# First experts: token numbers as whole numbers in the rows, result transfers that take their offsets from the row slots, and row slots freed by landed results

### What is the reference?

```python
x = x + L0_conv(_ln_c(x))
t = _to_tokens(x)                                  # 16384 tokens of 128 channels
t = t + _L0_ffn_ref(_ln_t(t), W_router, W1, b1, W2, b2)   # the first experts
x = _from_tokens(t, x)
x = x + L1_conv(_ln_c(x))
t = _to_tokens(x)
t = t + _L1_ffn_ref(_ln_t(t), ...)
x = _from_tokens(t, x)

def _L0_ffn_ref(x, W_router, W1, b1, W2, b2):      # 8 experts, hidden size 512, top 2
    logits = x_flat @ W_router
    topk_p, topk_i = top_k(softmax(logits), 2)
    topk_p = topk_p / topk_p.sum(-1)
    combine = (one_hot(topk_i, E) * topk_p[..., None]).sum(1)
    for e in range(E):
        out = out + combine[:, e:e + 1] * (relu(x_flat @ W1[e] + b1[e]) @ W2[e] + b2[e])
```

### Which lines change?

The token number is written into the row as a whole number (u32) instead of a float. The result transfer takes its offsets from the row slot, so VectorE's copy of the token numbers into a tile of their own goes away. Since a slot is now read until the result has been sent, SyncE waits for `result_free` (the result of that slot has landed) instead of `out_ready` (the result of that slot has been formed) before it loads over it. The rows past the last tile are now the all-empty rows at the start of the scattered rows, whose token number is out of bounds; the table that tells where rows lie loses two steps. In the tail VectorE waits for those rows and signals, where it wrote out-of-bounds token numbers.

```diff
-RING, OUTS, LANDINGS = 8, 8, 4
+RING, LANDINGS = 8, 4
+OUTS = RING
...
-            pool.memset(env.zero[:, ROW - 1:ROW], float(TOKENS)).then_inc(zeroed, 1)
+            pool.memset(env.zero[:, ROW - 1:ROW].bitcast(U32), TOKENS).then_inc(zeroed, 1)
...
                 row = sp.value_load(env.row_table[0:1, bass.ds(i, 1)], min_val=0, max_val=(PAIRS + 1) * REGION - SLOT)
-                sp.wait_ge(out_ready, i + 1)
+                sp.wait_ge(result_free, i + 1)
                 sp.dma_start(rows[:, k, :], env.xg[bass.ds(row, SLOT), :]).then_inc(landed[k % (RING // 2)], 16)
...
             wait_apart(pool, out_ready, j * OUTS + k + RING + 1, env.passed)
-            pool.indirect_dma_start(env.yt, bass.IndirectOffsetOnAxis(ap=token[:, k:k + 1], axis=0), result[:, k, :], None,
+            pool.indirect_dma_start(env.yt, bass.IndirectOffsetOnAxis(ap=rows[:, k, C + 2:C + 3].bitcast(U32), axis=0), result[:, k, :], None,
                                     bounds_check=TOKENS - 1, oob_is_err=False).then_inc(stored[k % LANDINGS], 16)
             if k >= 2:
                 pool.wait_ge(stored[(k - 2) % LANDINGS], j * (16 * OUTS // LANDINGS) + 16 * ((k - 2) // LANDINGS + 1))
                 pool.sem_inc(result_free, 1)
...
-        pool.sem_inc(result_free, OUTS)
         for k in range(LANDINGS):
             pool.wait_ge(stored[k], groups * (16 * OUTS // LANDINGS))
+        pool.sem_inc(result_free, OUTS)
...
             out = bass.ds(i % OUTS, 1)
-            dve.tensor_copy(token[:, out], gate(i, 2))
             dve.scalar_tensor_tensor(result[:, out, :].rearrange("p k c -> p (k c)"), y[1], gate(i, 1), part[:, :], ALU.mult, ALU.add)\
                .then_inc(out_ready, 1)
+        dve.wait_ge(out_ready, total + RING)
         for k in range(OUTS - 1):
             i = total + k
-            dve.wait_ge(result_free, i + 1)
-            dve.tensor_scalar(token[:, bass.ds(i % OUTS, 1)], env.lane, 0.0, float(TOKENS), ALU.mult, ALU.add).then_inc(out_ready, 1)
+            dve.wait_ge(rows_ready, i + 1)
+            dve.sem_inc(out_ready, 1)
...
-                    act.activation(span_rows(c)[:, :, C + 2], env.token_no[:, slots_of(c)], ACT.Copy)
+                    act.activation(span_rows(c)[:, :, C + 2].bitcast(U32), env.token_no[:, slots_of(c)], ACT.Copy)
...
-            dve.tensor_scalar(env.totals[:, 1:2], total[0:1, :], float(RING + 1), None, ALU.add)
+            dve.tensor_scalar(env.totals[:, 1:2], total[0:1, :], float(2 * RING - 2), None, ALU.add)
...
-            link(dve.tensor_scalar(table[:, :], table[:, :], -float(REGION), None, ALU.add))
             link(dve.tensor_scalar(table_f[:, :], table_f[:, :], total, None, ALU.is_lt))
-            link(dve.tensor_tensor(table[:, :], table[:, :], table_f[:, :], ALU.mult))
-            dve.tensor_scalar(table[:, :], table[:, :], float(REGION), None, ALU.add).then_inc(counted, 1)
+            dve.tensor_tensor(table[:, :], table[:, :], table_f[:, :], ALU.mult).then_inc(counted, 1)
```

More of the change, by code:

```diff
@@ L410, in experts0 @@
     hh, hl = ([view(H0, F16) for e in range(2)] for n in ("hh", "hl"))
-    part, result, token = view(C), view(OUTS * C).rearrange("p (k c) -> p k c", k=OUTS), view(OUTS, U32)
+    part, result = view(C), view(OUTS * C).rearrange("p (k c) -> p k c", k=OUTS)
     hidden = [[env.psum[e][:, h * HALF:h * HALF + H0 // 2] for h in range(2)] for e in range(2)]
```

### What did one profiled run look like?

The page is one execution under the profiler, slowest core; times in us unless marked ns, Lnnn a source line. Parts: engine busy times, 40 slices in busy tenths (PEclk is TensorE's granted clock), DMA queues, the critical chain, the costliest instruction groups (busy, mean ns, idle before and its releaser), DMA issues. The chain is left out here.

```text
span 1328.5 us, 34996 instructions
## 1 busy us (share of the span) xinstructions
PE 1094.2 (82%) x9969; PEld 738.6 (56%) x9970; DVE 893.7 (67%) x2118; ACT 779.5 (59%) x2043; POOL 544.7 (41%) x422
## 2 busy tenths in 40 slices
PE   6869797886517899999999999937999999954698
PEld 2324354444307899999999999913444444412454
DVE  3653455774645677777777777725999999972577
ACT  5855576976604566666666666616666666612365
POOL 0000016655572232333333323243899999991000
PEclk9979998998757999999999999969999999985599
DMA  6200012221112211111111111121345554443000
GB/s 199 64 1 0 2 48 94 90 97 41 36 55 59 75 49 42 46 45 46 43 44 40 38 36 41 37 80 32 76 100 126 126 121 116 95 95 112 1 1 33
DMA packets 65435, 82.54 MB, mean 62 GB/s; under 512 B 10497, under 2 KB 51085, under 8 KB 65216
## 3 DMA queue, kind: packets, MB, share of 16 engines
q1 hardware_dynamic: 51776, 47.47, 12.3%
q0 software_dynamic: 13568, 33.78, 10.6%
HBM read 37.12 MB, written 28.88 MB: 50 GB/s over the span
## 5 line engine op out<-in xcount | busy, mean ns | idle before, releaser
L555 ACT ACTIVATE Y<-ps 128x256 f16<-128x256 f32 x584 | 216.1, 383 | 139.7 <-PE ps L512 85.1
L592 DVE SCALAR_TENSOR_TENSOR Y<-ps,Y 128x256 f16<-128x256 f32 x584 | 243.0, 422 | 78.9 <-ACT Y L555 63.9
L455 POOL DMA_INDIRECT expert_out<-Y x152 | 149.4, 983 | 327.7 <-DVE Y L611 311.4
L492 PE MATMUL ps<-Y,weights 128*128 128x128 f16 x1168 | 215.0, 221 | 9.0 <-DVE Y L592 6.8
L493 PE MATMUL ps<-Y,weights 128*128 128x128 f16 x1168 | 214.3, 221 | 0.0
L496 PE MATMUL ps<-Y,weights 128*128 128x128 f16 x1168 | 214.3, 221 | 0.0
L510 PE MATMUL ps<-weights,Y 128*128 128x128 f16 x1160 | 210.7, 220 | 2.9
L511 PE MATMUL ps<-weights,Y 128*128 128x128 f16 x1160 | 210.3, 220 | 0.0
L512 PE MATMUL ps<-weights,Y 128*128 128x128 f16 x1160 | 210.3, 220 | 0.0
L1048 POOL DMA_INDIRECT dispatched<-d_rows,slot x128 | 131.3, 1026 | 185.2 <-DVE slot L940 107.3
L1152 POOL TENSOR_TENSOR iv_pool_sum<-iv_pool_sum,iv_pool_part 128x1024 f32<-128x1024 f32 x80 | 193.3, 2416 | 9.9 <-DVE iv_pool_part L1370 3.3
(11 more groups left out here) (311 smaller groups left out, 2261.6 us busy)
## 6 DMA issues: line engine op xcount, KB each, us to landing
Y<-dispatched SPq DMA_DIRECT2D x152, 65.5 KB
X<-x SPq DMA_DIRECT2D x16, 512.0 KB, 4.4
iv_got<-expert_out SPq DMA_DIRECT2D x16, 512.0 KB, 4.3
X<-iv_pool_sum POOLq DMA_DIRECT2D x16, 512.0 KB, 4.5
X<-iv_own_sum POOLq DMA_DIRECT2D x16, 512.0 KB, 4.5
out<-X SPq DMA_DIRECT2D x16, 512.0 KB, 3.0
Y<-w_moe SPq DMA_DIRECT2D x8, 512.0 KB
expert_out<-Y POOLq DMA_INDIRECT x152
```

What stands on the lines that cost most here:

```text
L455: pool.indirect_dma_start(env.yt, bass.IndirectOffsetOnAxis(ap=token[:, k:k + 1], axis=0), result[:, k, :], None, bounds_check=TOKENS - 1, ...
L492: pe.matmul(out, high, xh, start=True, stop=False)
L555: act.activation(hh[e][:, part_cols[h]], hidden[e][h], ACT.Relu).then_inc(hi_ready[e], 1)
L592: dve.scalar_tensor_tensor(hl[e][:, cols], hidden[e][h], 0.0, hh[e][:, cols], ALU.max, ALU.subtract).then_inc(h_split[e], 1)
```

### How long did it take before?

| what | before |
|---|---|
| median of 3 runs | 1336.61 us (1336.02 to 1337.52) |
| the profiled execution | 1330.3 us, span 1328.5 us |
| granted TensorE clock, mean of the span | 0.919 |
| busy: PE, DVE, ACT, POOL | 82%, 67%, 59%, 41% |
| results of the first experts (L611) | 145, from 415.6 to 868.3 us |
| token copies (L610) | 145, median 154 ns |
| last indirect transfer issued (L455) | 878.6 us |
| steps on the table at L1033 to L1036 | 160 to 229 ns each, where they have a row |
| granted clock 455 to 460 us, then 460 to 465 us | 0.75, then 1.00 |

### What was expected?

TensorE was taken to set the pace in the first experts, except at rows 8 to 15, where SyncE also issues the pads. Costs of 8.5 us less 8 us for the copy gave +0.5 us: 1337.0 us, range 1329.5 to 1344.0.

### Faster or slower?

New time over old: 1.0068, so slower.

The changed kernel takes 1344.8 us (median of 12 runs, 1340.4 to 1348.1), the kernel before 1336.0 us on the same chips (12 runs). The ratio is 1.0068, 95% interval 1.005 to 1.0087: slower by 8.8 us. The forecast was 1337.0 us, 0.5 us slower than before, with a range to 1344.0.

A forecast was written before the change was run, and what follows sets the result against it.

The forecast's parts named there:

- Row 8, the first load that waits for a result, leaves some 7 us later: First experts, SyncE's loads of rows 8 to 15 with 28 pads: stretch starts some 7 us later, all on the path.
- 1 to 2 us for the clock: Same pad stretch: TensorE, starved for longer, runs longer at a low clock, costing a further 1 to 2 us, an estimate.
- Elsewhere a row still leaves about five tiles ahead, enough: First experts outside rows 8 to 15: loads still leave early enough despite the late release; no cost was counted.
- The removed copy gives 8 us: VectorE's token copy, 0.154 us and about 0.1 us of gap a tile: removal gains 13 us at most, 8 us taken.
- each of 51 waits by 0.25 us: TensorE's weight loads, 28 waits for the result and 23 for h splits: each 0.25 us shorter, 13 us at most.
- The table steps and the tail bring nothing: Two small table steps worth under 0.5 us; the tail should not grow, as last rows land while GpSimd still issues.
- The strongest way to the other side: Slower: ScalarE's waits replace VectorE's, copy gives back 2 us, late pads cost 9: 1343.5 us; chance of slower 0.37.

### Why was the prediction wrong?

The main cause of the measured 8.8 us is the late release of the row slots. With that one line changed alone (SyncE waits until the result of the slot has landed, instead of formed) the kernel was slower by 0.84%, 1345.9 against 1333.8 us; the whole change is slower by 0.68%. It works in two places, and the removed copy gives back less than both.

- **Row 8, the first load that waits for a result, leaves some 7 us later, and the issue of rows 8 to 15 with the 28 pads moves with it: right in its mechanism.** It left 7.3 us after the first result instead of 1.2, at the start of GpSimd's third transfer, and the first 16 steps (from the first result to the 17th) took 61.9 instead of 54.9 us. The forecast had 7 us there and 1 to 2 us for the clock. In the profiles with the release alone changed, for all rows or for rows 8 to 15, and with the whole change, these steps grew by 5.4 to 7.0 us. With only rows 8 to 15 released late the kernel was 0.34% slower (0.21 to 0.48), some 4.5 us; by what spreading the pads gained in either kernel the part is some 9 us, with a wide interval. SyncE's pace set these steps: with only the release changed the clock stayed at 1.00 and they took 60.3 us, with the whole change it was at 0.66 in every second stretch and they took 61.9. That the clock costs 1 to 2 us is neither shown nor excluded.
- **"Elsewhere a row still leaves about five tiles ahead, enough": this is the step that failed; it put the late release of all rows from 16 on at nothing.** The lead was five tiles and was enough indeed: rows from 16 on, held back by two results but released by VectorE, cost nothing that shows (ratio 1.0006). But released by GpSimd's report they cost 0.46% (0.28 to 0.64), 6 us, with no matmul waiting for rows; and with the early lead kept and only the moment moved behind GpSimd's transfer the kernel was 0.96% slower. The load then goes out with the transfer of a result (603.25 and 603.21 us) instead of 0.7 us ahead of it (600.58 and 601.29 us), and TensorE's weight loads sit idle with no releaser in the profile 9 to 15 times from 490 to 850 us, instead of 3 to 4 times. The profiles of these two runs have 31 and 10 steps of 128 in the even pace of 2.9 us, that of the kernel before 46; kernels with the same later code as before have 23 to 59, so that count alone decides nothing. The forecast looked for a row that comes too late and not for the moment at which its load goes out.
- **What the load meets.** The Trainium skill, page DMA: Bandwidth & Descriptors, section Queues, rings and completion order, says that each DMA engine takes turns between the queues that have work for it, a packet at a time. The trace agrees in part: with the load behind GpSimd's transfer 29% of the result packets from 490 to 850 us start within 0.1 us of a row-load packet, 5% in the kernel before, and the rest of the two transfers follows one upon the other (a DMA share of 0.43 in one us and 0.00 in the next two); what that does to TensorE is shown by no run here.
- **The removed copy gives 8 us: probably too much, a mis-sized term.** With the copy put back into the changed kernel the ratio rose from 1.0068 to 1.0113, 6 us; the kernel with only the late release, which has the copy, is at 1.0084, 2 us above the changed one. The intervals overlap, so 2 to 6 us is an estimate. The forecast shortened each of 51 waits by 0.25 us and left the pattern of the steps as it was. The 28 waits for the result went entirely (7.1 us), but the 23 for the split of the hidden values stayed (10.3 us before, 12.1 in 22 waits after), and 9.0 us of idle time with no releaser came. The short and long steps did shrink (3.85 and 2.54 us to 3.75 and 2.40), but the even steps vanished: 3 of 128 against 24 with the copy put back, and 13 more long steps than short ones, in runs of three (4.0, 3.8, 2.4 us).
- **The table steps and the tail bring nothing: as said.** From the last result to the end it took 460.1 us, 460.2 before. The whole numbers alone made no difference either (1.0004).
- **The strongest way to the other side** was given as 1343.5 us: the late pads at 9 us and a copy that gives back only 2. The time came out near it, 1344.8, and the low price of the copy may be right. But that way too had nothing for the rows from 16 on, which cost 6 us; its nearness is in part luck.

The sum: 4.5 + 6.1 us of late release less 2 to 6 us of copy is +5 to +9 us, against 8.8 measured. And with the 28 pads spread over 24 row loads the kernel with the change and the one without it come to the same ratio, 0.9984 and 0.9985: the change costs time here only where SyncE already has a backlog, or what the later rows cost and the copy gives cancels. Open are the share of each of the two places, why the moment alone cost more (0.96%) than moment and lead together (0.46%), and how transfers that go out together slow TensorE, if it is they that do.

### What carries over to other kernels?

When a buffer is freed by another event than before, two questions belong together: how much lead is left at the place where the issuing queue is already behind (here the pads, 5.2 us a row against tiles of 3), and with which other transfer the load now goes out. The queue that was behind passed the 6 us of its later start on to the first 16 steps almost whole, and spreading its side work removed that here. And where the engines swing between an even and an uneven pace, as here, do not take the sum of shortened waits (13 us, from which the forecast took 8) for the gain: look at which waits come in their place, and count the steps of each kind in more than one profile.

### What did the runs show that was not expected?

- The tiles have two paces: even, 2.9 us each, and uneven, 3.85 and 2.54 us in turn, 3.2 us a tile. Kernels that all release the later rows early had 34 to 52 long steps among 128, so single profiles of this stage differ by up to 9 us.
- The moment of a 65.5 KB load within a 2.9 us tile went with 0.96% of the kernel, while two tiles of lead were worth 0.06% and inside its noise.
- Idle time of TensorE's weight loads with no releaser came 9 to 15 times in every kernel whose row loads start together with the result transfers, and 3 to 4 times in every other.
- TensorE short of rows showed a clock of 1.00 in one kernel and of 0.66 in every second stretch in another, and both went at the pace of the loads.
